# Token rounding three sequences ahead and masking between the up products in the first experts; up products and silu earlier in the ternary part

### What does this kernel compute?

```python
def _L0_ffn_ref(x, gate_w, w13, w2, sw1, sw2, sw3, expert_bias):   # E = 8 experts, 2 per token
    scores = jax.nn.sigmoid(xf @ gate_w.T)
    _, sel = jax.lax.top_k(scores + expert_bias, 2)
    top_scores = ...                                   # of the two chosen, normalised
    routed = xf[order // 2] * ts_sorted[:, None]       # tokens sorted by expert
    xq = mxfp8_qdq(routed)                             # blocks of 32 share a power of two, e4m3 payload
    h13 = jax.lax.ragged_dot(xq, jnp.swapaxes(mxfp8_qdq(w13), 1, 2), counts)
    h = jax.nn.silu(h13[:, :256]) * h13[:, 256:]
    routed_out = jax.lax.ragged_dot(mxfp8_qdq(h), jnp.swapaxes(mxfp8_qdq(w2), 1, 2), counts)
    shared = jax.nn.silu(xf @ sw1.T) * (xf @ sw3.T) @ sw2.T
    return shared + routed_sum                         # both expert outputs of a token added

def _L1_ffn_ref(x, w1, g1, w2, g2, w3, g3):            # 256 -> 1024 -> 256
    def _linear_bit(x, w, g):
        xq = _act_quant(_rmsnorm(x, g))                # int8 grid, one scale per token
        return xq @ _ternary_quant(w).T                # weights -1, 0, 1 times one scale
    h = jax.nn.silu(_linear_bit(x, w1, g1)) * _linear_bit(x, w2, g2)
    return _linear_bit(h, w3, g3)
```

### What does the change do?

In the first experts: three buffers of rounded tokens, four of diagonals, two of masked tokens and two of rounded hidden values. The tokens of sequences 0, 1 and 2 are rounded ahead of the weight preparation, and those of b+3 behind the hidden values of b. The tokens of sequence 0 are masked ahead of the preparation; those of b+1 are masked by matmuls set between the up products of b, one behind each two experts. The down products go by halves of the hidden features and wait for each half. The loops are written out instead of rolled. In the ternary part the up products of b+1 stand at the start of TensorE's step b, and ScalarE's silu of b+1 ahead of its copy of the turned hidden values of b. The old copies of moved functions are left out of the diff.

```diff
-        zq = [T.sb(f"zq{u}", [P, TOP0, D], BF16) for u in range(2)]
-        diag = [T.sb(f"diag{u}", [P, TOP0, E0, P], BF16) for u in range(2)]
-        xm = T.sb("xm", [P, TOP0, KC, E0, P], BF16)
+        zq = [T.sb(f"zq{u}", [P, TOP0, D], BF16) for u in range(3)]
+        diag = [T.sb(f"diag{u}", [P, TOP0, E0, P], BF16) for u in range(4)]
+        xm = [T.sb(f"xm{u}", [P, TOP0, KC, E0, P], BF16) for u in range(2)]
...
-        hq = T.sb("hq", [P, TOP0, H0], BF16)
+        hq = [T.sb(f"hq{u}", [P, TOP0, H0], BF16) for u in range(2)]
...
-                def diagonals(b, u):
-
-                    wait(pool, hm_turned, HM * (b - 1))
+                for b in range(B):
+                    wait(pool, hm_turned, HM * (b - 3))
                     for k in range(TOP0):
-                        ins = nc.gpsimd.tensor_tensor(diag[u][:, k, :, :],
+                        ins = nc.gpsimd.tensor_tensor(diag[b % 4][:, k, :, :],
                                                       G.identb[:, :].unsqueeze(1).to_broadcast([P, E0, P]),
-                                                      mask[:, k, b, :].unsqueeze(2).to_broadcast([P, E0, P])
-                                                      if isinstance(b, int) else
-                                                      mask[:, k, bass.ds(b, 1), :].rearrange("p a e -> p (a e)")
-                                                      .unsqueeze(2).to_broadcast([P, E0, P]), ALU.mult)
+                                                      mask[:, k, b, :].unsqueeze(2).to_broadcast([P, E0, P]), ALU.mult)
                     ins.then_inc(diag_ready, 1)
-
-                per_sequence(pool, diagonals)
...
+                def quantise_tokens(b):
+                    o = Order(dve, token_order, b * TOKEN_STEPS)
+                    wait(dve, xm_turned, XM * (b - 2))
+                    for k in range(TOP0):
+                        ins = nc.vector.tensor_scalar(z[:, k * D:(k + 1) * D], xf[:, b, :],
+                                                      wslot[:, k, b:b + 1], None, ALU.mult)
+                    o.step(ins)
+                    mx_round(nc, o, mx, z[:, :], zq[b % 3][:, :, :].rearrange("p k d -> p (k d)")).then_inc(zq_ready, 1)
+                    assert o.n == TOKEN_STEPS, o.n
+
+                for b in range(3):
+                    quantise_tokens(b)
...
-                def step(b, u, next_one):
-                    if next_one:
-                        quantise_tokens(b + 1, 1 - u)
-                    if not is_zero(b):
+                for b in range(B):
+                    quantise_hidden(b)
+                    if b > 0:
                         add(b - 1)
-                    quantise_hidden(b)
-
-                dve.wait_ge(wq_ready, PAIRS)
-                quantise_tokens(0, 0)
-                one_by_one(dve, step)
+                    if b + 3 < B:
+                        quantise_tokens(b + 3)
...
+                def copy_tokens(b):
+                    wait(act, h_ready, b - 1)
+                    for n in range(XM):
+                        act.wait_ge(xm_turned, XM * b + n + 1)
+                        k, c, half = n // 4, n // 2 % 2, n % 2
+                        nc.scalar.copy(xm[b % 2][:, k, c, 4 * half:4 * half + 4, :].rearrange("p e t -> p (e t)"),
+                                       psA[n % 4][:, :]).then_inc(xm_ready, 1)
+
+                copy_tokens(0)
...
-                def step(b, u, next_one):
-                    if next_one:
-                        copy_tokens(b + 1)
+                copy_tokens(1)
+                gate(0)
+                for b in range(B):
+                    if b + 2 < B:
+                        copy_tokens(b + 2)
+                    if b + 1 < B:
                         gate(b + 1)
...
+                def turn_tokens(b, n):
+                    k, c, half = n // 4, n // 2 % 2, n % 2
+                    if n == 0:
+                        pe.wait_ge(zq_ready, b + 1)
+                        pe.wait_ge(diag_ready, b + 1)
+                    if n >= 4:
+                        pe.wait_ge(xm_ready, XM * b + n - 3)
+                    else:
+                        wait(pe, hm_ready, HM * (b - 3) + n + 1)
+                    nc.tensor.matmul(psA[n % 4][:, :], zq[b % 3][:, k, c * P:(c + 1) * P],
+                                     diag[b % 4][:, k, 4 * half:4 * half + 4, :].rearrange("p e t -> p (e t)"),
+                                     start=True, stop=True).then_inc(xm_turned, 1)
+
+                pe.wait_ge(shared_added, B)
+                for n in range(XM):
+                    turn_tokens(0, n)
+                pe.wait_ge(xm_ready, XM)
...
                 def up_projections(b):
-                    pe.wait_ge(xm_ready, XM * (b + 1))
                     wait(pe, h_taken, b)
                     for k in range(TOP0):
+                        pe.wait_ge(xm_ready, XM * b + (k + 1) * XM // TOP0)
                         for e in range(E0):
                             for c in range(KC):
-                                last = nc.tensor.matmul(psH[:, k, :], xm[:, k, c, e, :],
+                                last = nc.tensor.matmul(psH[:, k, :], xm[b % 2][:, k, c, e, :],
                                                         wT[:, 2 * e:2 * e + 2, c, :],
                                                         start=(e == 0 and c == 0), stop=(e == E0 - 1 and c == KC - 1))
+                            if e % 2 == 0 and b + 1 < B:
+                                turn_tokens(b + 1, 4 * k + e // 2)
                     last.then_inc(h_ready, 1)
 
-                def step(b, u, next_one):
-                    if next_one:
-
-                        turn_tokens(b + 1, 1 - u)
+                up_projections(0)
+                for b in range(B):
+                    if b + 1 < B:
                         up_projections(b + 1)
                     pe.wait_ge(hq_ready, b + 1)
+                    if b + 2 < B:
+                        pe.wait_ge(xm_ready, XM * (b + 3))
                     for n in range(HM):
                         c, half = n // 2, n % 2
                         for k in range(TOP0):
-                            last = nc.tensor.matmul(psA[n % 4][:, :], hq[:, k, c * P:(c + 1) * P],
-                                                    diag[u][:, k, 4 * half:4 * half + 4, :].rearrange("p e t -> p (e t)"),
+                            last = nc.tensor.matmul(psA[n % 4][:, :], hq[b % 2][:, k, c * P:(c + 1) * P],
+                                                    diag[b % 4][:, k, 4 * half:4 * half + 4, :].rearrange("p e t -> p (e t)"),
                                                     start=(k == 0), stop=(k == TOP0 - 1))
                         last.then_inc(hm_turned, 1)
-                    pe.wait_ge(hm_ready, HM * (b + 1))
                     wait(pe, added, b)
-                    for e in range(E0):
-                        for c in range(KC):
+                    for c in range(KC):
+                        pe.wait_ge(hm_ready, HM * b + (c + 1) * HM // KC)
+                        for e in range(E0):
                             last = nc.tensor.matmul(psO[:, :], hm[:, c, e, :], wT[:, PAIRS13 + e, c, :],
                                                     start=(e == 0 and c == 0), stop=(e == E0 - 1 and c == KC - 1))
                     last.then_inc(out_ready, 1)
-
-                turn_tokens(0, 0)
-                up_projections(0)
-                one_by_one(pe, step)
...
+                def silus(b, u):
+                    act.wait_ge(up_ready, b + 1)
+                    wait(act, h_ready, b)
+                    nc.scalar.activation(sil[:, :], psH[0][:, :], ACT.Silu, scale=undo[u][:, 0:1]).then_inc(sil_ready, 1)
+
                 def first(b, u):
                     act.wait_ge(turned, b + 1)
                     wait(act, up_ready, b - 1)
                     nc.scalar.copy(qT[u][:, :, :, :], psT[:, :, :, :]).then_inc(qT_ready, 1)
 
                 def step(b, u, next_one):
-                    act.wait_ge(up_ready, b + 1)
-                    wait(act, h_ready, b)
-                    nc.scalar.activation(sil[:, :], psH[0][:, :], ACT.Silu, scale=undo[u][:, 0:1]).then_inc(sil_ready, 1)
                     act.wait_ge(h_ready, b + 1)
                     wait(act, h_squared, b)
                     nc.scalar.activation(square[:, :], h[u][:, :], ACT.Square, accum_out=hh[:, u:u + 1])\
                         .then_inc(h_squared, 1)
                     if two_follow(b, next_one):
                         first(b + 2, u)
+                    if next_one:
+                        silus(b + 1, 1 - u)
                     act.wait_ge(turned3, b + 1)
...
                 first(1, 1)
+                silus(0, 0)
...
                     last.then_inc(up_ready, 1)
 
                 def step(b, u, next_one):
+                    if next_one:
+                        up_projections(b + 1, 1 - u)
                     if two_follow(b, next_one):
```

(26 more changed lines are left out.)

### What did one profiled run look like?

How to read it: one execution, slowest core, us unless ns; L and a number is a source line. 1 busy time by engine, 2 the same in 40 slices (tenths; PEclk the granted TensorE clock), 3 DMA queues, 4 the chain that set the end, 5 groups by cost and what they waited for, 6 DMA issues and landing times. The chain is left out here.

```text
span 2175.5 us, 30273 instructions
## 1 busy us (share of the span) xinstructions
PE 1700.2 (78%) x9672; PEld 1228.0 (56%) x9752; DVE 1364.5 (63%) x3653; ACT 821.7 (38%) x2391; POOL 525.7 (24%) x650
## 2 busy tenths in 40 slices
PE   3579977595233688898888599999689999788874
PEld 2344333263111366666666488888567777677773
DVE  6779866487664688888887246554443333356666
ACT  1124333364122466666666233333211111244342
POOL 0100022374200677777775210000000000000000
PEclk7599999798565899999999799999799999899997
DMA  1226400002740000000000500000400000422110
GB/s 58 102 73 197 146 1 0 1 1 73 62 89 29 11 1 1 2 1 1 1 1 1 171 14 14 1 1 1 182 1 1 0 0 0 155 78 82 43 45 8
DMA packets 69451, 89.76 MB, mean 41 GB/s; under 512 B 11648, under 2 KB 56288, under 8 KB 66112
## 3 DMA queue, kind: packets, MB, share of 16 engines
q1 hardware_dynamic: 63392, 81.32, 11.5%
q0 software_dynamic: 5920, 6.69, 2.2%
HBM read 75.39 MB, written 17.85 MB: 43 GB/s over the span
## 5 line engine op out<-in xcount | busy, mean ns | idle before, releaser
L3145 PE MATMUL moe_psG<-moe_w,moe_x2s 128*128 128x352 f32 x576 | 182.3, 466 | 9.1 <-DVE moe_act_row L3057 9.1
L3145 PEld LDWEIGHTS moe_psG<-moe_w,moe_x2s 128*128 128x128 f32 x576 | 111.0, 193 | 64.1 <-DVE moe_act_row L3057 9.7
L3057 DVE SCALAR_TENSOR_TENSOR moe_act_row<-moe_psG,moe_wfull,moe_gated 128x176 f32<-128x176 f32 x128 | 51.2, 401 | 151.7 <-ACT moe_gated L3091 126.1
L3091 ACT ACTIVATE moe_gated<-moe_psG 128x176 f32<-128x176 f32 x144 | 45.7, 318 | 240.8 <-PE moe_psG L3145 230.9
L3136 PE MATMUL moe_psY<-moe_w,moe_actT 128*128 128x256 f32 (+1 forms) x400 | 95.0, 379 | 0.0
L2671 ACT ACTIVATE l2x_probs<-l2x_psS,l2x_nmax 128x128 f32<-128x128 f32 x256 | 91.0, 372 | 9.2 <-DVE l2x_nmax L2585 8.8
L581 POOL TENSOR_TENSOR l0f_diag<-g_identb,l0f_mask 128x1024 bf16<-128x1024 bf16 x16 | 30.0, 1900 | 264.3 <-PE l0f_psA L835 245.3
L2455 POOL TENSOR_TENSOR l2x_probs<-l2x_probs,l2x_rtotal 128x512 f32<-128x512 f32 x64 | 66.9, 1046 | 87.8 <-DVE l2x_rtotal L2591 87.8
L2466 POOL TENSOR_TENSOR l2x_vsm<-l2x_vraw,l2x_smooth_row 128x512 f32<-128x512 f32 x64 | 84.6, 1342 | 2.6 <-ACT l2x_vraw L2705 2.2
L2816 PEld LDWEIGHTS l2x_psS<-l2x_kT,l2x_qT 128*128 128x128 f32 x512 | 66.8, 191 | 22.3 <-issue 17.9
L3136 PEld LDWEIGHTS moe_psY<-moe_w,moe_actT 128*128 128x128 f32 (+1 forms) x400 | 71.7, 190 | 8.2
(11 more groups left out here) (479 smaller groups left out, 4631.4 us busy)
## 6 DMA issues: line engine op xcount, KB each, us to landing
kT_ctx<-l0f_held SPq DMA_DIRECT2D x32, 256.0 KB, 3.5
v_ctx<-l0f_held SPq DMA_DIRECT2D x32, 256.0 KB, 3.5
l3a_kT<-kT_ctx SPq DMA_DIRECT2D x8, 1024.0 KB, 5.1
l3a_v<-v_ctx SPq DMA_DIRECT2D x8, 1024.0 KB, 5.6
l0f_wrow<-in_L_ffn_w SPq DMA_DIRECT2D x24, 256.0 KB, 3.0
moe_w<-in_L2f_w1T SPq DMA_DIRECT2D x2, 2816.0 KB, 12.7
moe_w<-in_L2f_w2T SPq DMA_DIRECT2D x1, 2816.0 KB, 22.2
l0f_wk<-in_L_xattn_Wk SPq DMA_DIRECT2D x1, 2048.0 KB, 11.2
```

Source lines behind the costliest of these rows:

```text
L3145: last = nc.tensor.matmul(psG[e % 3][:, 0:2 * I2], x2s[u][:, c, :], w1[:, c, e, :], start=(c == 0), stop=(c == KC - 1))
```

### How fast was the old version?

| | |
|---|---|
| median of 3 runs | 2183.69 us (2174.96 to 2184.7) |
| profiled execution, its own time | 2177.22 us |
| its span in the trace | 2175.5 us |
| TensorE busy | 1700.2 us (78%) |
| VectorE busy | 1364.5 us (63%) |
| ScalarE busy | 821.7 us (38%) |
| mean granted TensorE clock | 0.904 of full speed |
| first experts, weight preparation | 131 to 254 us |
| first experts, first up product to last addition | 265.5 to 410.3 us |
| ternary part, first up product to last product | 570.2 to 701 us |

### What was predicted before the run?

The prediction took a serial chain on TensorE to bound the first experts, and VectorE, waiting for silu, the ternary part. From 2183.7 us it took 18 us and 16 us: 2150 us, range 2136 to 2168.

### Did it help?

New time over old: 0.9847, so faster.

The changed kernel takes 2148.09 us (median of 4 runs, 2142.38 to 2151.57) where the kernel before takes 2180.8 us (4 runs); the ratio is 0.9847, 95% interval 0.9822 to 0.9872. It is 1.5% faster, and the time is 1.9 us from the forecast of 2150 us.

What follows compares the result with a forecast made beforehand.

Steps and rivals of the forecast that it cites:

- 18 us in the first experts: First experts' stage: about 18 us saved, the loop's 29 to 31 us less 12.5 us net loss ahead of it.
- 16 us in the ternary part: Ternary part: 2.4 us saved a sequence, 16 us in seven, from early silu.
- the first experts were a serial chain of 17.3 us a sequence with no engine full: First experts before: 17.3 us chain on TensorE, 4.5 masking to up products, 7.1 up products, 5.7 the rest.
- 29 to 31: First experts' loop: seven periods save about 4 us each, last sequences round no tokens; 29 to 31 us saved.
- TensorE's period becomes 13.3 us with the masking between the up products, and VectorE, at 12.9, is just as long: First experts' loop: up products with masking 8.9 us, hidden masking and down products 4.4; VectorE's own work about 12.9.
- the sum: Whole kernel: 2183.7 - 18 (first experts) - 16 (ternary part) = 2150 us, a few us open for TensorE's clock.
- three roundings ahead of the preparation cost 12.5 us net: Weight preparation: three roundings of 5.8 us delay everything 17.5 us; about 5 us no longer precede the first up product.
- the ternary part gains 2.4 us a sequence, 16 us in seven, because the wait for silu is replaced by one for the down products: Ternary part: 4.9 us silu wait goes, addition waits 3.8 us, gating covers 1.3; 2.4 us saved a sequence.
- Slower at 2195 us: Slower case: first experts keep 17 us period, 12.5 us delay unrepaid, additions wait out ternary gain; 2195 us, slower 0.02.

### Why the total was right, and where its steps were not

The forecast was 2150 us (2136 to 2168), from 18 us in the first experts and 16 us in the ternary part; measured were 2148.09 us against 2180.8, ratio 0.9847 (0.9822 to 0.9872). The main cause is that in both stages a round of the loop was a chain through several engines, with VectorE idle once in every sequence, 4.4 to 4.8 us (once 6.4) in the full rounds of the first experts and 4.9 to 5.7 us in the ternary part. In the first experts the chain was masking of hidden values, building of diagonals on GpSimd, masking of tokens, copies and up products, 17.3 us in all. More buffers and rounding ahead broke that chain, and VectorE no longer waits until the last two sequences: the loop fell from 144.9 to 116.0 us. In the ternary part the earlier up products and silu took VectorE's wait for silu away and left one of 2.9 to 3.1 us for the down products: 107.6 us instead of 126.7. The traces put 16.0 us to the first experts, after 12.8 us given back ahead of the loop, and 19.2 us to the ternary part. With the first experts' change alone the kernel took 2165.95 us (ratio 0.992), with the ternary change alone 2163.13 us (0.9913), and the stage that was left as before kept its wait. Within the first experts the buffers, the order of the addition on VectorE and the written-out loops were not taken one by one.

- **That the first experts were a serial chain of 17.3 us a sequence with no engine full**: right. The loop gained 28.8 us, forecast 29 to 31. The forecast counted 5.7 us for the hidden masking, the down products and waits; 1.2 to 1.4 us of them was TensorE waiting for GpSimd's diagonals, which had only two buffers, and 0.91 us for hidden copies.
- **That TensorE's period becomes 13.3 us with the masking between the up products, and VectorE, at 12.9, is just as long**: the two are level, as forecast, but at 12.7 us. VectorE's round is 12.7 us when nothing disturbs it, and TensorE's is 12.75 us where it holds the pace; the forecast had 4.4 us for its hidden masking and down products, where they took 4.0 of that round. In the changed kernel VectorE holds the pace: collisions with GpSimd raise its round to 14.2 us on average over the first five rounds, so TensorE has time to spare. That is why the interleaving, the most visible part of the diff, bought nothing here: with the masking in one block ahead of the up products the stage took 263.3 us against 263.2, and the kernel 2147.82 us.
- **The collision with GpSimd was missing from the sum.** Before, the building of diagonals fell into VectorE's idle time and its reads of PSUM. Now VectorE has no idle time, and in the trace eight instructions beside the building grow by 7.8 us in all. With seven buffers, so that one pair of eight is built in the loop, the loop took 108.5 us instead of 116.0. So two errors cancelled, which is luck: without most of the collisions the loop gains 36 us, not 29 to 31, and the collisions take 7.5 back. The Trainium skill, "SBUF — State Buffer", section "Who interferes with whom", has VectorE and GpSimd share a pair of ports: where an instruction of VectorE has two SBUF inputs and that of GpSimd reads SBUF, or VectorE is in a two-port mode, the second one to issue blocks until the first ends. The trace agrees: the rounding's last step, with two SBUF inputs and issued 0.6 us after the building began, took 2.27 us instead of 0.69, and gating, with one input in PSUM, kept its 0.68.
- **That three roundings ahead of the preparation cost 12.5 us net**: right, 12.8. The preparation is paced by VectorE, which waits for nothing in it, so each rounding ahead of it delays all by 5.8 us. Two of them moved behind it brought the first up product 11.6 us forward and the kernel to 2138.06 us.
- **That the ternary part gains 2.4 us a sequence, 16 us in seven, because the wait for silu is replaced by one for the down products**: the mechanism was right, and in the five steady rounds so was the size, 16.1 to 16.9 us before and 14.1 to 14.3 after, 2.4 us on average. Two offsets lie behind that: the old wait was mostly 5.4 to 5.7 us where the forecast took 4.9, and the new one 2.9 to 3.1 us where it allowed 2.5. Seven times 2.4 is 16.8, not 16, and the ends were not equal: the first round has no addition to wait for and went from 16.53 to 10.75 us, the last gained 3.4 us, and the end behind it lost 2.1. So 19.2 us instead of 16. With the addition set behind the next rounding the interval was 11.1 us and the kernel took 2133.54 us, which shows that the new wait stood on the path.
- **Slower at 2195 us**, if the loop kept its 17 us period: it did not come. Gating, the single `psH` and the hidden rounding do form a chain, and it fits into 12.7 us.

### What carries over to other kernels?

When engines wait for each other in turns, sum each one's own work for one round, find the largest sum and ask what keeps that engine from running without a gap; here, in part, it was a missing buffer of diagonals. How another engine's work is laid out in the round buys nothing while that engine has time to spare, as TensorE had here at 14.2 us a round against its own 12.75. Work set ahead of a loop is free only where the engine idles: put it behind a stage that this engine paces, not ahead of it. And once the pacing engine has no gaps left, what used to run in its gaps can collide with it, and the next wait in its queue comes to light.

### What did the runs show of the hardware?

- A building of diagonals by GpSimd stretched VectorE instructions that read and write SBUF: 0.43 us to 2.04, 0.69 to 2.27, 0.17 to 1.16. Gating, with one operand in PSUM, and the reduction beside it kept 0.68 and 0.67 us. GpSimd's own pair took 3.94 to 4.65 us, where it took 3.75 before.
- The time of a stage that no edit touched differed from trace to trace, and TensorE's granted clock with it. The stretch between the two changed stages took 163.3 to 167.0 us in seven traces and 172.4 us in the eighth. The granted clock in its first 40 and next 50 us was 0.65 and 1.00 at 163.5 us, 0.57 and 1.00 at 166.9 us, and 0.55 and 0.91 at 172.4 us, where TensorE was busy for 106.0 us instead of 96.0. What makes the clock differ stays open.
